# A residual kept centred through three norms, with fewer gate matmuls, another order of transfers and a relu that stays in PSUM

**Profile.** The page is one execution under the profiler, slowest core; times in us unless marked ns, Lnnn a source line. Parts: engine busy times, 40 slices in busy tenths (PEclk is TensorE's granted clock), DMA queues, the critical chain, the costliest instruction groups (busy, mean ns, idle before and its releaser), DMA issues.

```text
span 560.4 us, 7722 instructions
## 1 busy us (share of the span) xinstructions
PE 481.0 (86%) x2209; PEld 373.8 (67%) x2209; DVE 391.0 (70%) x650; ACT 304.4 (54%) x550; POOL 295.5 (53%) x220
## 2 busy tenths in 40 slices
PE   5886999955748979999999999997779967998985
PEld 3752899733538846787788877875679866455553
DVE  3143227558485759898988989889776685878683
ACT  3113122302514268777877778776457755767672
POOL 2102596403113029898988989889550022566563
PEclk9698999996765599999999999999579979899998
DMA  7992400230000068553544535420000000000000
GB/s 262 426 259 49 82 0 2 54 41 0 0 0 1 3 241 290 175 213 150 220 154 164 211 150 222 152 75 0 1 0 1 1 1 0 0 20 9 19 9 19
DMA packets 18516, 51.50 MB, mean 92 GB/s; under 512 B 4416, under 2 KB 13248, under 8 KB 14016
## 3 DMA queue, kind: packets, MB, share of 16 engines
q1 hardware_dynamic: 18208, 50.20, 27.0%
q10 hardware_dynamic: 288, 1.05, 0.5%
HBM read 47.31 MB, written 1.31 MB: 87 GB/s over the span
## 4 chain that ended last, share of the span: by engine, by line
issue 29%; PE 28%; DVE 16%; POOL 16%; ACT 4%; DMA 4%; POOLq 1%; SPq 1%; DVEq 1%; ACTq 0%
PE ps L430 9%; POOL relwl L1470 6%; POOL hidl L1426 6%; DVE hid L1244 4%; POOL small L1412 3%; PE ps L515 2%; PE ps L633 2%; PE ps L500 2%; DVE xc L1098 1%; DVE small L1104 1%; PE ps L624 1%; DVE xc L1111 1%; DVE small L1096 1%; ACT hidh L883 1%; DMA dsp<-dsp_rows 1%
## 5 line engine op out<-in xcount | busy, mean ns | idle before, releaser
L1426 POOL TENSOR_TENSOR hidl<-hid,hidh 128x512 fp32r<-128x512 f32 x128 | 166.2, 1301 | 49.5 <-ACT hidh L883 41.2
L1237 DVE TENSOR_TENSOR prod<-dsp,ps 128x512 f32<-128x512 f32 x128 | 88.0, 687 | 23.5 <-PE ps L535 8.9
L883 ACT ACTIVATE hidh<-hid 128x512 fp32r<-128x512 f32 x128 | 80.9, 633 | 42.0 <-DVE hid L1244 41.5
L1244 DVE TENSOR_TENSOR hid<-prod,ps 128x512 f32<-128x512 f32 x128 | 86.9, 680 | 0.0
L1412 POOL TENSOR_TENSOR small<-small 128x8 f32<-128x8 f32 x16 | 29.6, 1849 | 101.9 <-DVE small L1106 101.9
L865 ACT ACTIVATE ps<-ps 128x512 f32<-128x512 f32 x128 | 74.3, 581 | 0.0
L1470 POOL TENSOR_TENSOR relwl<-relw,relwh 128x512 fp32r<-128x512 f32 x32 | 46.8, 1461 | 40.0 <-DVE relwh L1359 40.0
L561 PE MATMUL ps<-hidh,W3hl 128*128 128x512 f32 x128 | 51.3, 401 | 4.1 <-POOL hidl L1426 1.7
L530 PE MATMUL ps<-yS,W1h 128*128 (+1 forms) x128 | 52.1, 407 | 1.3 <-ACT dT L877 0.7
L534 PE MATMUL ps<-yS,W2h 128*128 (+1 forms) x128 | 50.4, 394 | 0.6 <-DVE prod L1237 0.6
L561 PE MATMUL ps<-hidl,W3hl 128*128 128x512 f32 x128 | 50.4, 394 | 0.0
(11 more groups left out here) (235 smaller groups left out, 945.2 us busy)
## 6 DMA issues: line engine op xcount, KB each, us to landing
dsp<-dsp_rows SPq DMA_DIRECT2D x31, 1024.0 KB, 4.7
band_w<-in_band SPq DMA_DIRECT2D x1, 3584.0 KB, 20.6
band_w<-in_band SPq DMA_DIRECT2D x1, 2560.0 KB, 12.5
band_w<-in_band SPq DMA_DIRECT2D x1, 1536.0 KB, 6.9
late<-in_late SPq DMA_DIRECT2D x1, 1209.5 KB, 25.2
xR<-in_x ACTq DMA_DIRECT2D x2, 512.0 KB, 5.2
w1raw<-in_L_ffn_w SPq DMA_DIRECT2D x2, 512.0 KB, 27.8
w2raw<-in_L_ffn_w SPq DMA_DIRECT2D x2, 512.0 KB, 12.4
```

The costliest lines, as they stand in the source:

```text
L883: act.activation(hidh[e % 4][:, :], hid[e % 4][:, :], ACT.Copy).then_inc(S("hidh_sb"), 1)
L1237: TT(prod[e % 2][:, :], dsp[e // 4][:, e % 4, :], PS[2 + e % 2][:, :], ALU.mult).then_inc(S("prod_sb"), 1)
L1244: TT(hid[e % 4][:, :], prod[e % 2][:, :], PS[4 + e % 2][:, :], ALU.mult).then_inc(S("hid_sb"), 1)
L1426: TT(hidl[e % 4][:, :], hid[e % 4][:, :], hidh[e % 4][:, :].bitcast(F32), ALU.subtract).then_inc(S("hidl_sb"), 1)
```

**Old kernel.**

| | before |
|---|---|
| median of three runs | 564.38 us |
| profiled execution, its own time | 562.2 us |
| its span in the profile | 560.4 us |
| TensorE granted clock, mean | 0.901 |
| PE matmul busy | 481.0 us (86%) |
| DVE busy | 391.0 us (70%) |
| ACT busy | 304.4 us (54%) |
| POOL busy | 295.5 us (53%) |

**Task.**

```python
def _ln_t(v, eps=1e-05):
    m = jnp.mean(v, axis=-1, keepdims=True)
    s = jnp.var(v, axis=-1, keepdims=True)
    return (v - m) / jnp.sqrt(s + eps)

x = _L0_conv_ref(x, ...)                     # (16, 16, 16, 64), fp32
x = x + _L1_conv_ref(_gn(x), ...)            # ends in query * modulator @ w_proj + b_proj
t = _to_tokens(x)                            # 4096 tokens of 64 channels
t = t + _L2_attn_ref(_ln_t(t), Wp, bp, Wg)   # g = sigmoid(tanh(x Wp + bp) Wg); sum of g x over 16 tokens / sum of g
t = t + _L2_ffn_ref(_ln_t(t), gate_w, gate_b, w1, w2, w3)
t = t + _L3_attn_ref(_ln_t(t), Wq, Wk, Wv)   # softmax attention within each image
t = t + _L3_ffn_ref(_ln_t(t), Wr, br, W1, ...)

def _L2_ffn_ref(...):                        # 16 experts, hidden 128, the top two weigh the outputs
    logits = jnp.einsum('bsd,de->bse', x, gate_w) + gate_b
    dispatch = ...                           # top-2 probabilities, renormalised
    hidden = jax.nn.silu(h1) * h2
    return jnp.einsum('bseo,bse->bso', einsum(hidden, w3), dispatch)

def _L3_ffn_ref(...):                        # 8 experts, batch norm folded to scale and shift
    h = relu(bn1(x @ W1)); h = relu(bn2(h @ W2))
    return jnp.einsum('bfed,fe->bfd', h @ Wo + bo, w)
```

**Change tried.** The residual `t` is stored centred from the first norm to the end of the third; its sums over channels are kept in `tsum` and added back by POOL during the attention stage. The bias of the projection becomes a matmul. The second and third norm have no centring. The two gate matmuls of a block (high and low weights) become one with 32 columns, and DVE adds the halves and the bias. The order of the dispatch transfers, of the squares and of the scales is changed. In the last loop the second relu is written to PSUM.

```diff
@@ tables: the fold matrix gets centred columns and a column of sums
+    t["foldc"] = np.concatenate([t["fold"] - 1.0 / C, np.ones((P, 1))], 1).astype(np.float32)
@@ sync: transfers of the dispatch weights
-            spread(0, 1, 4).then_inc(S("dsp_in0"), 16)
             for c in range(1, 4):
                 sp.wait_ge(S("dT_sb"), c + 1)
                 sp.dma_start(dsp_rows[c], dT[:, c * BANK:(c + 1) * BANK]).then_inc(S("rows_out0"), 16)
+            spread(0, 1, 4).then_inc(S("dsp_in0"), 16)
+            for j in (1, 2):
+                spread(0, 4 * j, 4 * j + 4).then_inc(S(f"dsp_in{j}"), 16)
+            for c in range(4, 8):
+                sp.wait_ge(S("dT_sb"), c + 1)
+                sp.dma_start(dsp_rows[c], dT[:, c * BANK:(c + 1) * BANK]).then_inc(S("rows_out1"), 16)
+            sp.wait_ge(S("rows_out1"), 64)
+            spread(0, 12, 16).then_inc(S("dsp_in3"), 16)
             sp.wait_ge(S("rows_out0"), 48)
-            for k in range(CHUNKS):
+            for k in range(1, CHUNKS):
                 ...
@@ tensor
+            for q in range(NK):
+                mm(PS[4 + q][:, :], ident, K["bproj"].unsqueeze(1).to_broadcast([P, 4, P]), start=False, stop=False)
...
             def logits(quarter):
-                if not r:
-                    mm(PS[4 + h][:, 0:16 * NE], ident, K["gate_b"].unsqueeze(1).to_broadcast([P, 16, NE]), start=True, stop=False)
                 for n in range(8):
                     pe.wait_ge(S("yS_sb"), 2 * quarter + n // 4 + 1)
-                    for l in range(2):
-                        ins = mm(cols(PS[4 + h], 8 * r + n, NE), cols(yS, 8 * quarter + n, P), gw_hl[:, l, :],
-                                 start=False, stop=(r == 1 and n == 7 and l == 1))
+                    ins = mm(cols(PS[4 + h], 8 * r + n, 2 * NE), cols(yS, 8 * quarter + n, P), gw_hl.rearrange("p l e -> p (l e)"),
+                             start=True, stop=True)
...
             for quarter in range(NK):
                 turn_quarter(0, quarter)
-                if quarter:
-                    logits(quarter - 1)
-            logits(NK - 1)
+                logits(quarter)
@@ scalar
             def square(n, k):
-                act.wait_ge(S("ln_xc"), NK * (n - 1) + k + 1)
-                act.activation(cols(sq, k), cols(xc, k), ACT.Square).then_inc(S("ln_sq"), 1)
+                name, value = {1: ("ln_xc", k + 1), 2: ("win_added", 2 * (k // 2) + 2), 3: ("t_add", 2 * k + 2), 4: ("ln_xc", NK + k + 1)}[n]
+                act.wait_ge(S(name), value)
+                act.activation(cols(sq, k), cols(xc if n == 4 else t, k), ACT.Square).then_inc(S("ln_sq"), 1)
...
+            square(3, 2)
+            split_high(1, 0)
+            split_high(1, 1)
+            parts_out(1, 0)
+            square(3, 3)
+            split_high(1, 2)
+            ...
@@ scalar, last loop
-                act.activation(relu2[q][:, :], PS[2 + q % 2][:, :], ACT.Relu, bias=sh2[:, q:q + 1], scale=sc2[:, q:q + 1])\
-                    .then_inc(S("relu2_sb"), 1)
+                if isinstance(n, int) and n < 2:
+                    act.wait_ge(S("wsp_sb"), 2)
+                else:
+                    act.wait_ge(S("relw_sb"), n - 1)
+                act.activation(PS[6 + q % 2][:, :], PS[2 + q % 2][:, :], ACT.Relu, bias=sh2[:, q:q + 1], scale=sc2[:, q:q + 1])\
+                    .then_inc(S("relu2_ps"), 1)
@@ vector, first norm
+            def centred(k):
+                g = group(k)
+                dve.wait_ge(S("proj_ps"), k + 1)
+                p_k = PS[4 + k].rearrange("p (n c) -> p n c", c=C)
+                RED(tsum[:, g], p_k, AX.X, ALU.add).then_inc(S("dve_wrote"), 1)
+                dve.wait_ge(S("dve_wrote"), step())
+                STT(groups(t)[:, g], tsum[:, g].unsqueeze(2).to_broadcast([P, 8, C]), -1.0 / C, p_k, ALU.mult, ALU.add).then_inc(S("ln_xc"), 1)
@@ vector, second norm: numerators, additions, variances, scales and splits in a written order, without centring
+            numerator(0)
+            numerator(1)
+            attended(0)
+            attended(1)
+            numerator(2)
+            variance(2, 0)
+            variance(2, 1)
+            ...
@@ vector, routing
+                TT(lg[:, g], both[:, :, 1], row(K["gate_b"]), ALU.add).then_inc(S("dve_wrote"), 1)
+                dve.wait_ge(S("dve_wrote"), step())
+                TT(lg[:, g], lg[:, g], both[:, :, 0], ALU.add).then_inc(S("dve_wrote"), 1)
@@ vector, expert loop
             def add_chunk(i, done):
-                tk = t[:, bass.ds(i * 256, 256)]
-                TT(tk, tk, PS[7][:, 0:256], ALU.add).then_inc(S("t_add"), 1)
+                ...
+                TT(sk, sk, both[:, :, C:C + 1], ALU.add).then_inc(S("sum_add"), 1)
+                TT(tk, tk, both[:, :, 0:C], ALU.add).then_inc(S("t_add"), 1)
@@ vector, third norm
+            variance(3, 0)
+            variance(3, 1)
+            variance(3, 2)
+            scale(3, 0)
+            scale(3, 1)
+            add_chunk(CHUNKS - 1, CHUNKS)
+            split_low(3, 0)
+            ...
@@ vector, last loop
-                    TT(relw[q].rearrange("p (b n) -> p b n", b=2), relu2[q].rearrange("p (b n) -> p b n", b=2),
+                    TT(relw[q].rearrange("p (b n) -> p b n", b=2), PS[6 + q % 2].rearrange("p (b n) -> p b n", b=2),
@@ gpsimd, after the third norm
+            TS(tsum, tsum, 1.0 / C, None, ALU.mult).then_inc(S("pool_wrote"), 1)
+            for k in range(NK):
+                pool.wait_ge(S("y_ready"), 2 * NK + k + 1)
+                ...
+                TT(tg, tg, tsum[:, g].unsqueeze(2).to_broadcast([P, 8, C]), ALU.add).then_inc(S("mean_back"), 1)
```

More of the change, by code:

```diff
@@ L47 @@
 MIDDLE = dict(gnavg=P, hsum=P, ctx=P, q=P, gate=C, bctx=1, bq=1, bgate=1, bmod=1, mod=P, proj=P, bproj=P)
-LATE = dict(band=4 * P, wpT=C, wg=2, bp=1, wq=P, wk=P, wvT=C, gate_w=NE, gate_b=NE, rev=NE, fold=C, wr=2 * E2, br=E2,
+LATE = dict(band=4 * P, wpT=C, wg=2, bp=1, wq=P, wk=P, wvT=C, gate_w=NE, gate_b=NE, rev=NE, fold=C, foldc=C + 1, wr=2 * E2, br=E2,
             sel2=NPAIR * P, w2=NPAIR * P, Wo=NPAIR * C, bo=C) | {k: NPAIR for k in BN}
@@ L246, in build @@
         V1h, V1l = (at(n, [P, NPAIR, P], BASE + 10 * BIG + o, F32R) for n, o in (("V1h", 6144), ("V1l", 0)))
-        relu1, relu2, relw = four("relu1_", 4), four("relu2_", 5), four("relw", 6)
+        relu1, relw = four("relu1_", 4), four("relw", 6)
         relwh, relwl = four("relwh", 0, F32R), four("relwl", 1, F32R)
@@ L264, in build @@
         lmean, lvar, lrstd = tiny(NBP), tiny(NBP), tiny(NBP)
+        tsum = tiny(NBP)
         gexp, gg, rden = tiny(NBP), tiny(NBP), tiny(NBP)
@@ L327, in _ @@
                 sp.dma_start(dsp_rows[c], dT[:, c * BANK:(c + 1) * BANK]).then_inc(S("rows_out0"), 16)
+            spread(0, 1, 4).then_inc(S("dsp_in0"), 16)
[6 more added lines that the diff above has]
+            spread(0, 12, 16).then_inc(S("dsp_in3"), 16)
             sp.wait_ge(S("rows_out0"), 48)
-            for k in range(CHUNKS):
+            for k in range(1, CHUNKS):
                 for j in range(4):
[L331 to L339, removed]
+                    sp.wait_ge(S("prod_sb"), (k - 1) * NE + 4 * j + 4)
+                    spread(k, 4 * j, 4 * j + 4).then_inc(S(f"dsp_in{j}"), 16)
             out_v = out.rearrange("b (h a) w c -> b (h a) (w c)", a=1).rearrange("b h (w x) -> b (h w) x", w=W2)
@@ L567, in fold_out @@
                 for j in range(4):
-                    ins = mm(cols(PS[7], j, C), cols(moeC, j, P), K["fold"], start=True, stop=True)
+                    ins = mm(cols(PS[7], j, C + 1), cols(moeC, j, P), K["foldc"], start=True, stop=True)
                 ins.then_inc(S("fold_ps"), 1)
@@ L703, in second @@
                 if not (isinstance(n, int) and n < 2):
-                    pe.wait_ge(S("relu2_sb"), n - 1)
+                    pe.wait_ge(S("relu2_ps"), n - 1)
                 mm(PS[2 + q % 2][:, :], cols(K["w2"], q, P), relu1[q][:, :], start=True, stop=True).then_inc(S("l2_ps"), 1)
@@ L811, in project_tanh @@
                     .then_inc(S("tanh_sb"), 1)
-            square(1, 0)
-            square(1, 1)
+            for k in range(NK - 1):
+                square(1, k)
             turned_out(0)
-            square(1, 2)
+            square(1, 3)
             for k in range(1, NK):
                 turned_out(k)
-                if k == 1:
-                    square(1, 3)
                 project_tanh(k - 1)
@@ L841, in parts_out, with normed_parts @@
                     act.activation(cols(yS, k), PS[k % 4][:, :], ACT.Copy).then_inc(S("yS_sb"), 1)
[L843 to L847, removed]
+            def normed_parts(n0):
+                square(n0 + 2, 0)
+                square(n0 + 2, 1)
                 split_high(n0, 0)
@@ L856, in normed_parts @@
                 parts_out(n0, NK - 1)
-            normed_parts(0)
+            square(2, 0)
+            square(2, 1)
+            split_high(0, 0)
+            square(2, 2)
+            square(2, 3)
```

(142 more changed lines are left out.)

**After the run.** Faster: a run takes 4.5% less time than it did.

The changed kernel takes 539.96 us (median of four, 535.42 to 544.4), the kernel before beside it 563.95 us: a ratio of 0.9549 with an interval of 0.950 to 0.960. One of its four executions, the one of 544.4 us, fell in a slower state of the chip, and the ratio leaves it out. The profiled execution took 538.8 us, its span is 536.9 us.

The account below looks back on a forecast made before the run. Handover stretches between norm and matmul loop, and the loops, were taken to bind. Gains 3 + 8.5 + 0.5 + 0.5 - 1 + 4 = 15.5 us gave about 549 us, range 541 to 557.

Parts of the forecast that it names:

- First norm: First norm: four bias additions of 0.70 us leave DVE, reordered squares and scales fill waits; 3 us off.
- added bias matmuls: First norm: the four added bias matmuls fall into TensorE's wait for the modulated input; no cost given.
- Second norm and routing: Second norm and routing: routing starts about 9 us earlier, less 0.9 us for DVE additions; 8.5 us net.
- DVE's added additions: Routing: two added DVE additions per half cost 0.9 us.
- The gate matmuls: Second norm and routing: 32 gate matmuls instead of 64 take half the time, 6.5 us less.
- The centring: Second norm: four reductions and four subtractions of about 0.69 us go, some 5.5 us of DVE.
- The two bias matmuls that went: Routing: two bias matmuls of 0.85 us leave the chain.
- Transfers: Dispatch transfers: the new order saves one round trip but sends the second piece later; gain 0.5 us.
- Expert loop: Expert loop: one tiny DVE addition in each chunk, a loss of 1 us.
- Third norm: Third norm: DVE relieved, but third square waits and seven TensorE blocks of about 1.97 us follow; gain 0.5 us.
- Last loop: Last loop: PSUM operand ends weighting's contention with POOL, the 1.40 us cast keeps its own; 0.5 us per chunk, 4 us.
- The way to a slower kernel: Last loop: ScalarE waits for DVE with two PSUM relu buffers; 22 us lost, 570 us; chance of slower 0.03.

**Why the prediction was wrong in size.**

The direction and all places of gain were forecast; the sum was 15.5 us and the spans differ by 23.5 us. The main causes of the 24 us, shown by putting back one thing at a time in the changed kernel of 539.96 us: DVE no longer reads two SBUF operands beside POOL in the last loop (relu back in SBUF alone: 549.59 us, that loop 10.5 us longer than in the changed kernel), TensorE's gate matmuls are halved (two per block again: 546.19 us, the stretch of second norm, routing and transfers 6.4 us longer), and the centring is gone from two norms (back again, together with the old order of the work around it: 548.25 us, that stretch 4.9 us and the third norm 3.8 us longer, of which the attention stage gives 1.3 us back). These are not to be added: they were each measured with the others in place.

- **First norm, forecast 3 us.** Four bias additions of 0.70 us leave DVE and the order is tightened. Measured 2.9 us. From the modulation matmuls to the projection matmuls it took 8.2 us before and after, so the added bias matmuls do fall into a wait. Nothing of this stretch was put back alone, so what each part gives is argued.
- **Second norm and routing, forecast 8.5 us, with half a microsecond more for the transfers; measured 11.5 us together.** The forecast's own figures, routing about 9 us earlier less 0.9 us for DVE's added additions, give 8.1 and not 8.5 us. The gate matmuls were sized rightly: 6.5 us forecast, 6.4 us measured, with TensorE busy for 20.34 of 20.60 us there before the change and 14.18 of 14.20 us after it. The centring was undersized: the forecast left it about a microsecond beside the matmuls, and with it and the old order around it back the stretch is 4.9 us longer. DVE then delivers the first quarter 2.4 us later and each next one 3.6 us after the last, no faster than the low-clock TensorE works one off (1.8 us of turns and 1.7 us of gate matmuls), so that TensorE can catch nothing up. How much of the 4.9 us is the order was not tested. The two bias matmuls that went, 0.85 us each on the chain before, were not tested alone.
- **Transfers, forecast a gain of 0.5 us.** The sign was wrong: with the old order back the product of expert 4 comes 1.6 us earlier. The forecast counted the round trip that is saved (a store of 4.3 us on the chain before) and named the later second piece, the one with experts 1 to 3, but did not price it: DVE waits 4.36 us for it at once.
- **Expert loop, forecast a loss of 1 us.** Measured 0.6 us; each small addition takes 0.15 us.
- **Third norm, forecast 0.5 us, measured 2.5 us.** The step that failed was that DVE's relief is worth almost nothing, because seven TensorE blocks of about 1.97 us at the low clock would follow whatever DVE does. Before, TensorE stood idle for 1.75 us behind its first block of turns, for DVE's second low part. After, the first two blocks run as one of 3.65 us, and DVE begins its last low part 16.0 instead of 18.7 us after the last hidden product. The low clock was not kept either: the granted clock was 0.50 from 397 to 409 us before, and after the change it rose to 0.81 and 1.00 between 388 and 396 us, where a block took 1.09 us. But this is not what the gain is made of. In the kernel with TensorE's old order of turns and gate matmuls, whose third norm is the changed one, the clock stayed at 0.50 from 380 to 396 us and the stretch took 24.9 us: 2.1 of the 2.5 us are there without the risen clock. With centring and the old order of DVE's and ScalarE's work back the stretch was 28.3 us. Why the clock rose in one kernel and not in the other stays open.
- **Last loop, forecast 4 us at 0.5 us per chunk, measured 9.0 us at 1.13 us per chunk, of which the loop has eight.** This was the largest miss. The mechanism was right, the failing step was that the cast of 1.40 us "keeps its own" contention, and so the size. Before, the weighting with two SBUF inputs either waited for POOL, or ran ahead of it in 0.69 us; then it delayed POOL's subtraction (1.46 us on average, 1.28 us after), and the cast that follows it met POOL at work and took 1.37 to 1.40 us. The cast took 0.84 us on average before, 0.45 us after; with the weighting out of POOL's way it falls in most pairs behind POOL's end and takes 0.43 us. The average weighting went from 0.91 to 0.69 us. TensorE's wait for POOL's result fell from 9.1 to 3.0 us over the loop, and TensorE became the limit, busy for 68.75 of 75.15 us. How the 9 us divide between weighting, cast and subtraction was not measured apart.

  With the relu in SBUF again the kernel took 549.59 us, and with the relu in SBUF but the expert weights read from PSUM 540.75 us, so the count of SBUF operands is the cause and not where the relu is written. The Trainium skill, SBUF — State Buffer, section "Who interferes with whom", states this rule: a DVE instruction with two SBUF inputs contends with a GpSimd instruction that reads SBUF, and one with at most one SBUF input outside the two-port modes does not; a cast can use such a mode. The traces agree in each part: 1.24 to 1.80 us for the weighting with two SBUF inputs beside POOL, 0.69 us with one; 1.38 us for the cast beside POOL, 0.43 us without.
- **The way to a slower kernel** was that two PSUM buffers would make ScalarE wait for DVE in every pair. They did not: ScalarE's waits ahead of the second relu are 8.7 us in all, and 8.1 us of them end with TensorE.

**What to carry to other kernels.**

When two engines exclude each other, do not price the contention by the longer instruction alone: ask what the freed engine does to the next instruction in the loop, and take as the bound the engine that is left (here TensorE, at 1.8 us per pair and 1 us of folds per chunk). In this loop of DVE and GpSimd, one operand of the two-input DVE instruction moved to PSUM freed both engines, whichever operand it was. In a stretch of handovers, work out the period of each engine per tile; a saving on the slower one is worth only the distance to the next, so two savings have to be priced together, and a kernel with both put back is what shows it. And where the granted clock is higher after a change, look for a run of the same code in which it is not, before the gain is put down to it: here the clock was worth 0.4 of 2.5 us.

**What the runs showed of the hardware.**

TensorE was busy for 20.34 of 20.60 us in the routing stretch before and its granted clock stayed at 0.50 throughout; the same kind of work got 0.82 over 4 us in the profile of the kernel with TensorE's old order, and transposes and matmuls of 128 columns got 1.00 in the third norm after the change. With the same code in the third norm the granted clock rose to 1.00 there in five kernels' profiles and stayed at 0.50 through the transposes in a sixth. Eight transposes took 1.97 us at the lower level and 1.09 us at the upper. At the lower level a gate matmul of 32 columns cost as much as one of 16: 8 of 32 columns took 1.72 us, 16 of 16 columns took 3.41 us, about 0.21 us each. DVE's cast from SBUF to SBUF took 0.43 us alone and 1.37 to 1.40 us while POOL's subtraction ran.
